# The low-rank adapter term of a mixture-of-experts layer, addressed by batch instead of masked

## The diff under test

Each batch reads its adapter's index into a TensorE register, and the matmuls take that adapter's 96 columns of `lat` and its 96 rows of `lbt`; 96 is six groups of rank 16, which hold the high and low halves and their pairs. The three-part product of 128 columns becomes 8 matmuls per tile; the float32 product becomes one float16 matmul of 96 rows. The activations are split by ScalarE (`high_xa`, 96 rows) and VectorE (`low_xa`, 32 rows) in place of the masked scaling. The tables are built ahead of the tiles, in a longer opening; the scales of `x` and `h` are chosen per batch. 12 chunks instead of 18 are handled in stage one, and 25 tiles instead of 21 have their shared experts ahead of the routed ones.

```diff
-    S1T = 21
+    S1T = 25
+    ROWS = 6 * RANK
...
-        Q1 = 18
+        Q1 = 12
...
-        sum_step = {q: 5 * q // 3 for q in range(Q1)}
-        sum_slot = {q: FIRST + 2 * (q - Q1) for q in range(Q1, QN)}
+        sum_step = {q: 5 * q // 2 for q in range(Q1)}
+        sum_slot = {q: FIRST + 5 * (q - Q1) // 3 for q in range(Q1, QN)}
...
-                nc.scalar.activation(xt[:, t % 2, :, :, :], p_tx, ACT.Copy).then_inc(s_xt, 1)
+                nc.scalar.activation(xt[:, t % 2, :, :, :], p_tx, ACT.Copy, scale=col(js, t // TPB)).then_inc(s_xt, 1)
+            def high_xa(t):
+                a.wait_ge(s_xa, t + 1)
+                nc.scalar.activation(xa16[0:ROWS], p_xa, ACT.Copy, scale=fb[0:ROWS, t // TPB:t // TPB + 1]).then_inc(s_xah, 1)
...
             def step(c):
-                if 0 <= c + 1 < T:
+                if 3 <= c + 1 < T:
                     copy_xt(c + 1)
-                if 0 <= c - 1 < T:
+                if 1 <= c - 1 < T:
                     high_h(c - 1)
+                if 2 <= c + 1 < T:
+                    high_xa(c + 1)
...
+            nc.scalar.activation(a_rows[:, HI, :], w_src[:, KD * D:KD * D + D], ACT.Copy, scale=rexp[:, 2, 1:2]).then_inc(s_tah, 1)
+            a.wait_ge(s_adapt, 9)
+            copy_xt(0)
+            a.wait_ge(s_tbs, 1)
+            nc.scalar.activation(b_rows[:, :, :, 0:4 * RANK].rearrange("p k a (g r) -> p (k a) g r", g=4),
+                                 b_scaled.rearrange("p (m r) -> p m r", r=RANK).unsqueeze(2).broadcast_to([P, KD * NA, 4, RANK]),
+                                 ACT.Copy).then_inc(s_tbh, 1)
...
+            copy_xt(1)
+            a.wait_ge(s_pt, KD + 1)
+            nc.scalar.activation(lat_part(HI), p_lat_part(HI), ACT.Copy).then_inc(s_lat, 1)
+            copy_lbt(0)
+            copy_lbt(1)
+            high_xa(0)
+            copy_xt(2)
+            high_h(0)
+            high_xa(1)
...
-            def scale_xa(t):
-                v.wait_ge(s_xa, t + 1)
-                V.tensor_scalar(xam[:, :], p_xa, col(lmask, t // 2), None, ALU.mult).then_inc(s_xam, 1)
+            def low_xa(t):
+                b = t // TPB
+                rows = slice(2 * RANK, 4 * RANK)
+                v.wait_ge(s_xah, t + 1)
+                V.scalar_tensor_tensor(out=xa16[rows], in0=p_xa[rows], scalar=fb[rows, b:b + 1], in1=xa16[rows],
+                                       op0=ALU.mult, op1=ALU.subtract).then_inc(s_xam, 1)
...
+            V.tensor_tensor(b_scaled.rearrange("p (k a r) -> p k a r", k=KD, a=NA), b_in,
+                            st8.unsqueeze(1).unsqueeze(3).broadcast_to([P, KD, NA, RANK]), ALU.mult).then_inc(s_tbs, 1)
+            split_x(1)
...
+            V.tensor_copy(lat_part(LO), p_lat_part(LO)).then_inc(s_lat, 1)
+            for m in range(2, 4):
+                v.wait_ge(s_pt, KD + 2 + m)
+                V.tensor_copy(lbt[0:ROWS, 2 * m:2 * m + 2, :].rearrange("p a d -> p (a d)"), p_lbt[m]).then_inc(s_lbt, 1)
...
+            low_xa(0)
+            split_x(2)
+            v.wait_ge(s_hcon, 4)
+            low_h(0)
+            low_xa(1)
...
             def low_rank(t):
                 pe.wait_ge(s_xt, t + 1)
...
+                if t % TPB == 0:
+                    b = t // TPB
+                    adapter[b] = pe.value_load(aidx[0:1, b:b + 1], min_val=0, max_val=NA - 1)
                 if t >= 1:
                     pe.wait_ge(s_xam, t)
-                split_matmul(p_xa, lambda k, a_: lat[:, k, a_, :], lambda k, b_: xt[:, t % 2, b_, k, :],
-                             KD, True).then_inc(s_xa, 1)
+                e = adapter[t // TPB]
+                for k in range(KD):
+                    for b_ in (HI, LO):
+                        mm = pe.matmul(p_xa, lat[:, k, ds(e, 1), :].rearrange("p a n -> p (a n)"), xt[:, t % 2, b_, k, :],
+                                       start=(k == 0 and b_ == HI), stop=(k == KD - 1 and b_ == LO))
+                mm.then_inc(s_xa, 1)
...
-                pe.matmul(p_h[b], xam[:, :], lbt[:, :], start=False, stop=True).then_inc(s_h, 1)
+                e = adapter[t // TPB]
+                pe.matmul(p_h[t % 2], xa16[0:ROWS], lbt[0:ROWS, ds(e, 1), :].rearrange("p a d -> p (a d)"),
+                          start=False, stop=True).then_inc(s_h, 1)
...
             def step(c):
-                if 0 <= c < T:
-                    cond(c)
-                if 0 <= c + 1 < T:
+                if c >= 2:
+                    cond_main(c)
+                cond_delta(c)
+                if c + 1 < T:
                     low_rank(c + 1)
...
-            for c in range(-2, T):
+            transpose_x(0)
+            cond_main(0)
+            transpose_x(1)
+            pe.wait_ge(s_tal, 1)
+            for a_ in (HI, LO):
+                for k in range(KD):
+                    mm = pe.transpose(p_lat[a_][:, k, :], a_rows[:, a_, k * P:(k + 1) * P], ident16[:, :])
+            mm.then_inc(s_pt, 1)
+            pe.wait_ge(s_tbl, 1)
+            for m in range(4):
+                if m == 3:
+                    pe.wait_ge(s_lat, 2)
+                for a_ in range(2):
+                    for c in range(KD):
+                        mm = pe.transpose(p_lbt[m][:, a_ * D + c * P:a_ * D + (c + 1) * P], b_rows[:, c, 2 * m + a_, :],
+                                          ident16[:, :])
+                mm.then_inc(s_pt, 1)
+            low_rank(0)
+            cond_main(1)
+            transpose_x(2)
+            for c in range(T):
                 step(c)
```

More of the change, by code:

```diff
@@ L60, in adaln_moe_kernel @@
     SLOTS = (ET + 1) * P
+    assert NA <= E and NA % 2 == 0 and ROWS == 96
     assert TPB == 2 and ET % 2 == 1 and S1T % 2 == 1 and (T - S1T) % 2 == 1 and N1 % 2 == 0
@@ L117, in adaln_moe_kernel, with take_u @@
         xinv = last_u[:, 2 * D + 4 * B:2 * D + 4 * B + T]
-        rexp = last_u[:, 2 * D + 4 * B + T:2 * D + 4 * B + T + 12].rearrange("p (r c) -> p r c", r=3)
+        at_u = [2 * D + 4 * B + T]
+        def take_u(n):
+            at_u[0] += n
+            return last_u[:, at_u[0] - n:at_u[0]]
+        NP = 3 + NA
+        rexp = take_u(3 * NP).rearrange("p (r c) -> p r c", r=3)
+        fb, jb, js, idxf = [take_u(B) for _ in range(4)]
+        srow, st8, f8, j8 = [take_u(NA) for _ in range(4)]
+        wcap = take_u(2)
+        assert at_u[0] <= KD * H
         hscale, hinv = hbound[:, 2, :], hbound[:, 3, :]
@@ L123, in adaln_moe_kernel @@
         wr32 = early[:, P:P + KD * E].rearrange("p (k e) -> p k e", k=KD)
-        pcol = early[:, P + KD * E:P + KD * E + 4]
         actx.close()
         stage_late = wd[:, E - 1, :, :, :].rearrange("p k a d -> p (k a d)").bitcast(F32)
-        by_kind = [w[:, E - 1, :, :, :].rearrange("p k a d -> p (k a d)").bitcast(F32) for w in (wg, wu, wd)]
+        by_kind = [[w[:, e, :, :, :].rearrange("p k a d -> p (k a d)").bitcast(F32) for w in (wg, wu, wd)]
+                   for e in (E - 1, E - 2)]
+        lat = wd[:, 4, :, :, :].rearrange("p k a d -> p (k a d)")[:, 0:KD * NA * ROWS].rearrange(
+            "p (k a n) -> p k a n", k=KD, a=NA)
+        lbt = wg[:, 4:6, :, :, :].rearrange("p e k a h -> p (e k a h)")[:, 0:NA * D].rearrange("p (a d) -> p a d", a=NA)
+        b_rows = wd[:, 2, :, :, :].rearrange("p k a d -> p (k a d)")[:, 0:KD * NA * ROWS].rearrange(
+            "p (k a n) -> p k a n", k=KD, a=NA)
+        a_rows = wg[:, 2, :, :, :].rearrange("p k a h -> p (k a h)")[:, 0:2 * D].rearrange("p (a d) -> p a d", a=2)
+        u_free = wu[:, 2, :, :, :].rearrange("p k a h -> p (k a h)").bitcast(F32)
+        b_scaled = u_free[:, 0:D]
+        match = u_free[:, D:D + B * NA].rearrange("p (b a) -> p b a", a=NA)
+        chosen = u_free[:, D + B * NA:D + 2 * B * NA].rearrange("p (b a) -> p b a", a=NA)
         w_src = wd[:, 0:2, :, :, :].rearrange("p e k a d -> p (e k a d)").bitcast(F32)
@@ L177, in halves @@
             return ps[:, bank, 0:k * P].bitcast(F16).rearrange("p (a k n) -> p a k n", a=2, k=k)
-        p_tx, p_th, p_xa = halves(3, KD), halves(1, KD), ps[:, 2, 0:P]
+        p_tx, p_th, p_xa = halves(3, KD), halves(1, KD), ps[0:ROWS, 2, 0:P]
         p_h = [ps[:, 4, :], ps[:, 5, :]]
-        p_cw, p_lat, p_lbt = [ps[:, b, :] for b in (4, 5, 6, 7)], ps[:, 2, :], ps[:, 0, :]
-        split_pairs = [(p_lat.rearrange("p (k n) -> p k n", k=KD), lat[:, :, HI, :], lat[:, :, LO, :], 1)] + \
-                      [(p_cw[k], cw[:, k, HI, :], cw[:, k, LO, :], 0) for k in range(KD)]
+        p_cw, p_lat = [ps[:, b, :] for b in (4, 5, 6, 7)], [halves(2, KD)[:, 0], halves(0, KD)[:, 0]]
+        p_lbt = [ps[0:ROWS, b, :].bitcast(F16) for b in (1, 6, 7, 0)]
         p_rank, p_count = ps[:, 0, 0:TE], ps[:, 0, TE:2 * TE]
@@ L202, in adaln_moe_kernel @@
         s_csum, s_pmx = sems("s_csum", "s_pmx")
-        s_par, s_pc = sems("s_par", "s_pc")
+        s_par, s_pc, s_lb, s_adapt = sems("s_par", "s_pc", "s_lb", "s_adapt")
+        s_tah, s_tal, s_lat = sems("s_tah", "s_tal", "s_lat")
```

(135 more changed lines are left out.)

73 lines of the change are left out of this document (34 added, 39 removed).

## What the kernel has to compute

```python
# x: (16, 256, 512) float32; adapter_idx: (16,) int32, one adapter of 8 for each batch
H = einsum('btd,od->bto', x, W)                      # W: (512, 512)
xa = einsum('btd,brd->btr', x, A[adapter_idx])       # A: (8, 16, 512), rank 16
delta = einsum('btr,bor->bto', xa, Bm[adapter_idx])  # Bm: (8, 512, 16)
h = H + delta * scalings[adapter_idx][:, None, None]
scores = softmax(h @ W_router); the best 2 of 8 experts, weighted by their scores
routed = sum over both of (silu(h @ We_gate[e]) * (h @ We_up[e])) @ We_down[e]   # 352 wide
shared = (silu(h @ Ws_gate) * (h @ Ws_up)) @ Ws_down                             # 704 wide
out = x + routed + shared
```

## The kernel as it stood

| | before |
|---|---|
| device time, median of 3 runs | 1046.97 us (1045.97 to 1050.01) |
| the profiled execution's own time | 1045.22 us |
| its span | 1043.5 us |
| TensorE (PE) matmul busy | 1010.4 us (97%) |
| VectorE (DVE) busy | 550.4 us (53%) |
| ScalarE (ACT) busy | 545.0 us (52%) |
| GpSimd (POOL) busy | 313.5 us (30%) |
| share of the chain that ended last | PE 74%, DVE 13%, DMA 8%, ACT 2% |

### Profiler output for the unedited kernel

One profiled execution on the slowest core, in us unless ns is written; L12 is line 12 of the kernel. 1 busy time (PEld: TensorE's weight loads), 2 busy tenths in 40 slices (PEclk: granted clock), 3 DMA queues, 4 the chain that ended last, 5 costly groups with the idle time before them and its releaser, 6 DMA issues.

```text
span 1043.5 us, 22611 instructions
## 1 busy us (share of the span) xinstructions
PE 1010.4 (97%) x7483; PEld 624.7 (60%) x7484; DVE 550.4 (53%) x1447; ACT 545.0 (52%) x747; POOL 313.5 (30%) x422
## 2 busy tenths in 40 slices
PE   4999999899999999999999999999999999989997
PEld 3666666556556666666666666666666666645654
DVE  6888887377766665663333333333333333444453
ACT  3788876534555544445555555555555555422332
POOL 1011002001777300024444444444444544330000
PEclk9999999999999999999999999999999999999999
DMA  5567767523334532124444444444444444382111
GB/s 172 170 232 235 228 234 248 192 72 133 89 120 128 133 119 89 52 72 81 83 87 81 80 83 83 85 80 81 81 88 74 88 83 78 63 281 80 61 60 40
DMA packets 66953, 120.56 MB, mean 116 GB/s; under 512 B 13592, under 2 KB 23976, under 8 KB 66376
## 3 DMA queue, kind: packets, MB, share of 16 engines
q0 software_dynamic: 19216, 46.31, 22.5%
q1 hardware_dynamic: 47688, 73.57, 21.6%
HBM read 75.80 MB, written 52.71 MB: 123 GB/s over the span
## 4 chain that ended last, share of the span: by engine, by line
PE 74%; DVE 13%; DMA 8%; ACT 2%; SPq 1%; issue 1%; ACTq 0%; DVEq 0%
PE ps L1264 28%; PE ps L1316 23%; PE ps L1271 14%; DMA wu<-in_x_dram 5%; PE ps L1296 4%; PE ps L1152 3%; DVE wg L788 1%; PE ps L1145 1%; DVE small L749 1%; DVE h L794 1%; DVE wg L818 1%; DVE wu L818 1%; DMA ht_dram<-hturn 1%; DMA out_dram<-acc 1%; DVE wg L786 1%
## 5 line engine op out<-in xcount | busy, mean ns | idle before, releaser
L1264 PE MATMUL ps<-wg,ht 128*128 (+1 forms) x1080 | 325.3, 313 | 4.0 <-DMA ht<-ht_dram 3.9
L1264 PE MATMUL ps<-wu,ht 128*128 (+1 forms) x1080 | 325.0, 313 | 0.0
L1316 PE MATMUL ps<-wd,at 128*128 (+3 forms) x1215 | 286.5, 381 | 3.2 <-ACT at L720 3.2
L1085 DVE SCALAR_TENSOR_TENSOR act<-ps,cu,act 128x352 f32<-128x352 f32 x135 | 78.8, 584 | 361.8 <-ACT act L727 361.6
L731 ACT ACTIVATE a<-act,fsm 128x352 f16<-128x352 f32 x135 | 79.4, 588 | 236.1 <-DVE fsm L765 236.1
L1316 PEld LDWEIGHTS ps<-wd,at 128*128 128x128 f16 (+1 forms) x1215 | 117.7, 98 | 132.3 <-issue 9.6
L720 ACT ACTIVATE at<-ps 128x768 f16<-128x768 f16 x135 | 109.3, 810 | 131.3 <-PE ps L1296 131.3
L1271 PE MATMUL ps<-wg,ht 128*128 (+1 forms) x540 | 163.0, 312 | 0.0
L1271 PE MATMUL ps<-wu,ht 128*128 (+1 forms) x540 | 163.0, 313 | 0.0
L1264 PEld LDWEIGHTS ps<-wg,ht 128*128 128x128 f16 x1080 | 105.6, 98 | 61.3 <-DMA ht<-ht_dram 4.4
L1264 PEld LDWEIGHTS ps<-wu,ht 128*128 128x128 f16 x1080 | 105.9, 98 | 56.0
(11 more groups left out here) (193 smaller groups left out, 1073.0 us busy)
## 6 DMA issues: line engine op xcount, KB each, us to landing
wu<-in_x_dram SPq DMA_DIRECT2D x32, 256.0 KB, 4.5
h_dram<-h SPq DMA_DIRECT2D x32, 256.0 KB, 2.1
ht_dram<-hturn SPq DMA_DIRECT2D x32, 256.0 KB, 2.4
ht<-ht_dram SPq DMA_DIRECT2D x32, 256.0 KB, 3.1
acc<-in_x_dram SPq DMA_DIRECT2D x21, 256.0 KB, 2.7
sum_dram<-acc SPq DMA_DIRECT2D x21, 256.0 KB, 2.0
out_dram<-sum_dram POOLq DMA_DIRECT2D x21, 256.0 KB, 8.0
sum_dram<-in_x_dram POOLq DMA_DIRECT2D x12, 256.0 KB, 6.9
```

What stands on the lines that cost most here:

```text
L1085: V.scalar_tensor_tensor(out=act[:, :], in0=p_u[s.par], scalar=col(cu, s.n), in1=act[:, :], op0=ALU.mult, op1=ALU.mult).then_inc(s_a, 1)
L1264: pe.matmul(dst[s.par], ht[:, s.hpar, HI, k, :], weights(w, s, e, k, wh), start=(k == 0 and wh == HI), stop=False)
L1316: mm = pe.matmul(p_y[prev.par], at[0:rows, prev.par, a_, k, :], weights(wd, prev, e, k, b_)[0:rows], start=(m == 0), stop=(m == len(parts) ...
```

## Expected

The prediction took TensorE to bound stage one, with the other engines close behind. Stage one's 19 us saving, against 5 us for the opening and 2 us for slots and final copy, gave 12 us less: 1035 us, range 1026 to 1043.

## Timing with the edit

The edit cost 3.3% of the run time.

The changed kernel takes 1081.45 us (median of 4 runs, 1078.68 to 1083.96), against 1046.7 us for the kernel before in the same comparison: 1.0326 times as long, 95% interval 1.0309 to 1.0343. Its profiled span is 1079.9 us, 36.4 us over the 1043.5 of before.

A forecast was written before the change was run, and what follows sets the result against it.

The forecast's parts named there:

- a step that was priced at 2 us: Shared slots: six more chunk splits, with a longer final copy of 25 tiles, estimated to add 2 us.
- That TensorE set the pace of stage one before the change: Stage one: TensorE busy 19.96 of 20 us, against VectorE 16.93 and ScalarE 16.08; 5.28 us a tile.
- the size of what it saves: Stage one, TensorE's matmuls: 0.85 to 0.9 us less per tile, so TensorE alone would need about 4.4 us.
- That a tile would then take 4.6 us: Stage one, with the other engines close behind TensorE: 4.6 us a tile, 0.65 us less.
- the 19 us that were forecast for it: Stage one: 0.65 us less per tile over 29 tiles, 19 us saved.
- its strongest way to the other side: Stage one: in-order queues couple the two-engine split to chunk work, keeping 5.2 us a tile; 1056 us, slower overall given 0.07.
- The opening: Before the first tile is finished: tables built by long copies on ScalarE and VectorE, estimated to add 5 us.
- That the four moved tiles cost the same: Shared slots: the four tiles moved ahead of the routed slots cost the same before or after them.
- The prediction's way to the slower side: Stage one stays at 5.2 us a tile, opening costs 8 us, slots 3: 1056 us; slower overall given 0.07.

## Afterwards

### Why the prediction was wrong

The forecast was 1035 us, 12 us faster; the kernel took 1081.45 us, 3.3% slower than before.

**The main cause** is a step that was priced at 2 us: six more chunks of expert weights, moved from stage one into the shared slots, together with a longer final copy. In the shared slots ahead of the routed ones it cost 29.3 us, and 3.4 us near the end. Most of this is not the chunks' work but the time at which they are loaded. The new spacing of 5/3 slots puts nine of 18 chunks on odd slots, and the in-order queue of loads issues seven of these behind the store of a tile's sum and behind a load that waits for that store to land. The chunk then lands after ScalarE has reached it, ScalarE's copy for TensorE stands behind it, and TensorE waits, 21.7 us over 11 times against 2.3 us before. With only these loads issued ahead of the store, the time fell to 1059.24 us, 22 us less, the waits to 7.8 us, and the granted clock of TensorE over these slots was 1.00 instead of 0.97. About 7 us of the 29.3 stayed, and no run shows whether they are the chunks' own work. The 3.4 us near the end are one longer wait, 14.5 us instead of 11.5, which was 11.8 with the old schedule and its 21 tiles. The prediction put a price on the added splits and the longer copy, and did not ask where in the queue the odd slots' loads stand.

**That TensorE set the pace of stage one before the change** was right (busy for 19.96 us of 20), and so was the size of what it saves: where nothing held it, one tile took 4.36 us from main product to main product, 4.4 was forecast. **That a tile would then take 4.6 us** failed: it took 5.26 us, against 5.22 before, so the 19 us that were forecast for it did not come. Nothing was saturated (TensorE busy for 16.81 us of 20, ScalarE 15.69, VectorE 15.35). What held it was a chain through two in-order queues: ScalarE's split of a weight chunk behind its wait for the low-rank product, and the load of `x` behind the load of the next chunk. Without ScalarE's part in the low-rank activations the period was 5.06 us, with VectorE's work cut by 12 us in 150 (a shorter low half of the chunks) it was 5.07, with either of the two queues reordered 5.09; with both reordered, and the odd slots' loads issued early, 4.69 us, close to the 4.6 that was forecast, but by orders that the forecast kernel doesn't have. The prediction did name such a coupling of the in-order queues, as its strongest way to the other side, and gave it too little weight.

**The opening** was put at 5 us and cost 8.3: VectorE's low half of `h` of tile 2 started at 49.71 us instead of 41.43. VectorE's steps for the tables lie on the chain of waits from 21.45 to 25.55 us. From 30 to 40 us TensorE was busy for 5.56 us (9.32 before), and the main product of tile 2 behind that took 4.65 us instead of 2.75, at a granted clock of 0.58 from 38.0 to 42.6 us. No run took the opening apart, so how the 8.3 us divide between the tables and these waits stays open.

**That the four moved tiles cost the same** before or after the routed slots held: the undisturbed shared slot is 5.9 us in both places, and the routed slots took 448.6 us against 449.0. The end of stage one, from the low half of `h` of tile 28 to the first shared slot, which the prediction left out, is 5.1 us shorter, 17.5 us instead of 22.6; with the old schedule and its 18 chunks it was 24.6, so this goes with the fewer chunks.

The prediction's way to the slower side, at 1056 us, had stage one at 5.2 us a tile and the opening at 8 us, which is close to what came; it had 3 us for the slots and the copy, where 29.3 and 3.4 came.

With the old schedule restored and the new low-rank term kept, the kernel took 1063.97 us, and with all three queue orders changed 1045.97 us, no different from before (ratio 0.9999, interval 0.9974 to 1.0024). So the low-rank term's gain in matrix work is real: in that run TensorE was busy for 19.76 us of 20 at 4.69 us a tile, where it had been for 19.96 at 5.22. But the opening (7.7 us in that run), the slots (6.8) and the longer stretch behind the routed ones (4.1) use it up. No run had the orders changed together under the old schedule, so whether the term would gain there is open.

### What to carry to other kernels

When a change alters a spacing or a phase, list where each transfer now stands in its issuing queue and what stands ahead of it: a load that falls behind a store inherits the store's wait, even where the DMA engines are half idle (their mean busy share was 0.44 from 300 to 400 us here). When the pacing engine gets faster, look for the waits that it used to hide (here 16.6 us of waits for `x` that cost TensorE 1.6 us), and follow them through every in-order queue. If several single reliefs each bring a little, they may be links of one chain, and only together do they show what it held.

### What the runs showed of the hardware

A stall in the slots could cost more than its length. In the changed kernel the nine matmuls of one down product, after 4.12 us of idle time, took 3.55 us, and 2.11 us in the slot ahead of it (TensorE's timeline):

```profile
325.63 2.11 PE L1419 MATMUL ps<-wd,at 128*128 128x512 f16 x9
335.89 3.55 PE L1419 MATMUL ps<-wd,at 128*128 128x512 f16 x9 [4.12 <-ACT at L772]
```

The granted clock was 1.00 while TensorE worked from 326.0 to 331.5 us, and 0.56 from 335.9 to 339.2 us, behind the idle time. The Trainium skill, page "TensorE: Matmul & The Clock Gate", Part 1, says that the throttled state is the default and that activity releases it; the trace agrees, 3.55 against 2.11 us for the same nine matmuls after idle time and after work. From 300 to 400 us the granted clock is 0.95, where the kernel before has 1.00; between the levels of 1.2 and 2.4 GHz that is about a tenth of the stretch at the lower one.

The reading of an adapter's index into a TensorE register and the addressing of the tables by it left at most a small trace: 3.3 us of issue time (time in which TensorE waited for nothing that the profile shows) in all in front of 30 tiles' low-rank products.
